# Layer-1 projection of a two-layer recurrent block: the heads' centring moved into the query and key weights

### What does this kernel compute?

```python
def _feature_map(x, gamma, beta):          # x: heads of 16 values
    mu = x.mean(-1, keepdims=True)
    var = ((x - mu) ** 2).mean(-1, keepdims=True)
    xn = (x - mu) * jax.lax.rsqrt(var + EPS_LN) * gamma + beta
    ...                                     # outer product of xn with itself

q = (hidden_states @ Wq.T).reshape(Bh, Th, H, FD)   # H = 16, FD = 16
k = (hidden_states @ Wk.T).reshape(Bh, Th, H, FD)
v = (hidden_states @ Wv.T).reshape(Bh, Th, H, HD)   # HD = 64
qf = _feature_map(q, gamma, beta)
kf = _feature_map(k, gamma, beta)

# the whole
xn = _layernorm(x);  s = _L0_attn_ref(xn, ...);  g = _silu(_L0_ffn_ref(xn, L0_ffn_rhs));  x = x + s * g
xn = _layernorm(x);  s = _L1_attn_ref(xn, ...);  g = _silu(_L1_ffn_ref(xn, ...));         x = x + s * g
```

### What was edited?

Centring moved, squares from PSUM.

The query and key weights are no longer cast during the attention stage. In the gate stage they are loaded in fp32, each head's mean over its 16 columns is subtracted in eight pieces by VectorE (tiles 6 to 13), and the bf16 result is stored to where the projection loads it. In the projection the three centring instructions and the buffers `uc` and `m32` are gone. ScalarE squares `pqk` straight from PSUM as soon as its 8 matmuls are done, ahead of the copy of `pv`; the normalisation reads `pqk` too, and only after it is the bank free.

```diff
-CAST = [... (("wo", NK * D), ("wqk2", NK * 512), ("wv2", NK * D), ("wo2", NK * D)) ...]
+CAST = [... (("wo", NK * D), ("wv2", NK * D), ("wo2", NK * D)) ...]
...
-                        if v in (20, 50) and 1 <= P <= 14:
+                        if v in (20, 50) and 1 <= P <= 12:
...
 def phase_gate(pr, t):
+        wq = pr.sbuf(ps, "c_wq", [128, NK * 512], F32)
+        wc = pr.sbuf(ps, "c_wc", [128, NK * 512], BF16)
+        wm = [pr.sbuf(ps, f"c_wm{i}", [128, 32], F32) for i in range(2)]
...
                 group(1)
+                s.dma_start(out=wq[:], in_=d["wqk2"].ap()).then_inc(q_ld, 16)
...
+                    if g == 16:
+                        s.wait_ge(q_ok, NK)
+                        s.dma_start(out=d["h_wqk2"].ap(), in_=wc[:]).then_inc(q_st, 16)
...
+                def centre(k):
+                    if k == 0:
+                        v.wait_ge(q_ld, 16)
+                    c = slice(k * 512, (k + 1) * 512)
+                    v.tensor_reduce(wm[k % 2][:], wq[:, c].rearrange("p (a b) -> p a b", b=16), AX.X, ALU.add)
+                    v.drain()
+                    v.tensor_scalar(wm[k % 2][:], wm[k % 2][:], 1.0 / 16.0, None, ALU.mult)
+                    v.drain()
+                    v.tensor_tensor(wc[:, c].rearrange("p (a b) -> p a b", b=16),
+                                    wq[:, c].rearrange("p (a b) -> p a b", b=16),
+                                    AP(wm[k % 2], 0, [[32, 128], [1, 32], [0, 16]]), ALU.subtract).then_inc(q_ok, 1)
...
                     if g >= 1:
                         update(g - 1)
+                    if 6 <= g < 6 + NK:
+                        centre(g - 6)
...
 def lin_project(...):      # TensorE
                     if g >= g0 + 2:
-                        pe.wait_ge(uc_ok, k_ - 1)
+                        pe.wait_ge(un_ok, k_ - 1)
+                    for k in range(NK):
+                        ins = pe.matmul(pqk[g % 2][:], ...)
+                    ins.then_inc(qk_ok, 1)
                     if g >= g0 + 1:
                         pe.wait_ge(v_ev, k_)
-                    for k in range(NK):
-                        pe.matmul(pqk[g % 2][:], ...)
...
                            # ScalarE
+                    a.wait_ge(qk_ok, k + 1)
+                    if k >= 1:
+                        a.wait_ge(v_ok, k)
+                    a.activation(us[:], pqk[g % 2][:], AT.Square).then_inc(us_ok, 1)
+                    if g + 3 < gend:
+                        std_of(g + 3)
                     a.wait_ge(pj_ok, k + 1)
                     ...
                     a.copy(AP(v1, ...), pv[:]...).then_inc(v_ev, 1)
-                    a.wait_ge(uc_ok, k + 1)
-                    if k >= 1:
-                        a.wait_ge(v_ok, k)
-                    a.activation(us[:], uc[g % 2][:], AT.Square).then_inc(us_ok, 1)
-                    if g + 3 < gend:
-                        std_of(g + 3)
...
                            # VectorE
-                    v.wait_ge(pj_ok, k + 1)
-                    v.tensor_reduce(m32[g % 2][:], pqk[g % 2][:]..., AX.X, ALU.add)
-                    v.drain()
-                    v.tensor_scalar(m32[g % 2][:], m32[g % 2][:], 1.0 / 16.0, None, ALU.mult)
-                    v.drain()
-                    v.tensor_tensor(uc[g % 2][:]..., pqk[g % 2][:]..., AP(m32[g % 2], ...), ALU.subtract).then_inc(uc_ok, 1)
...
                     v.tensor_tensor(un[g % 2][:]...,
-                                    uc[g % 2][:]...,
+                                    pqk[g % 2][:]...,
                                     AP(r32[g % 2], ...), ALU.mult).then_inc(un_ok, 1)
```

More of the change, by code:

```diff
@@ L27 @@
 WITEM = [(n, o) for n in ("wg", "wu", "wd") for o in range(0, 8 * INNER, WCH)]
-CAST = [(n, o) for n, w in (("wo", NK * D), ("wqk2", NK * 512), ("wv2", NK * D), ("wo2", NK * D)) for o in range(0, w, D)]
+CAST = [(n, o) for n, w in (("wo", NK * D), ("wv2", NK * D), ("wo2", NK * D)) for o in range(0, w, D)]
 RPAIR = (2, 5, 8, 11)
@@ L1136, in phase_gate @@
                                               pr.sem("c_g_ev"), pr.sem("c_a_ok"), pr.sem("c_x_ok"))
+        wq = pr.sbuf(ps, "c_wq", [128, NK * 512], F32)
+        wc = pr.sbuf(ps, "c_wc", [128, NK * 512], BF16)
+        wm = [pr.sbuf(ps, f"c_wm{i}", [128, 32], F32) for i in range(2)]
+        q_ld, q_ok, q_st = pr.sem("c_qld"), pr.sem("c_qok"), pr.sem("c_qst")
         NG = NTILE // 4
@@ L1174, in sp_prog @@
                     s.wait_ge(x_st[i], 16 * NTILE // 2)
+                s.wait_ge(q_st, 16)
             blk.sync(sp_prog)
@@ L1265, in lin_project @@
         xnT = [pr.sbuf(ps, f"e_xnT{i}_{sq}", [128, D], BF16) for i in range(2)]
-        uc = [pr.sbuf(ps, f"e_uc{i}_{sq}", [128, 512], F32) for i in range(2)]
         us = pr.sbuf(ps, f"e_us_{sq}", [128, 512], F32)
@@ L1271, in lin_project @@
         small = pr.sbuf(ps, f"e_small_{sq}", [128, 8 * NT], F32)
-        m32 = [pr.sbuf(ps, f"e_m32{i}_{sq}", [128, 32], F32) for i in range(2)]
         v32 = [pr.sbuf(ps, f"e_v32{i}_{sq}", [128, 32], F32) for i in range(2)]
@@ L1289, in lin_project @@
         xq_st = pr.sems("a_xqst", 4)
-        pj_ok, uc_ok, us_ok, v_ok, sd_ok, un_ok, ub_ok = (pr.sem("e_pj_ok"), pr.sem("e_uc_ok"), pr.sem("e_us_ok"),
+        pj_ok, qk_ok, us_ok, v_ok, sd_ok, un_ok, ub_ok = (pr.sem("e_pj_ok"), pr.sem("e_qk_ok"), pr.sem("e_us_ok"),
                                                          pr.sem("e_v32_ok"), pr.sem("e_sd_ok"), pr.sem("e_un_ok"),
@@ L1354, in project @@
                     if g >= g0 + 2:
-                        pe.wait_ge(uc_ok, k_ - 1)
+                        pe.wait_ge(un_ok, k_ - 1)
+                    for k in range(NK):
+                        ins = pe.matmul(pqk[g % 2][:], xnT[g % 2][:, k * 128:(k + 1) * 128], wqk[:, k * 512:(k + 1) * 512],
+                                        start=(k == 0), stop=(k == NK - 1))
+                    ins.then_inc(qk_ok, 1)
                     if g >= g0 + 1:
                         pe.wait_ge(v_ev, k_)
-                    for k in range(NK):
-                        pe.matmul(pqk[g % 2][:], xnT[g % 2][:, k * 128:(k + 1) * 128], wqk[:, k * 512:(k + 1) * 512],
-                                  start=(k == 0), stop=(k == NK - 1))
                     for hf in range(2):
@@ L1479, in dve_prog @@
                     k = k_of(g)
-                    v.wait_ge(pj_ok, k + 1)
-                    v.tensor_reduce(m32[g % 2][:], pqk[g % 2][:].rearrange("p (a b) -> p a b", b=16), AX.X, ALU.add)
-                    v.drain()
-                    v.tensor_scalar(m32[g % 2][:], m32[g % 2][:], 1.0 / 16.0, None, ALU.mult)
-                    v.drain()
-                    v.tensor_tensor(uc[g % 2][:].rearrange("p (a b) -> p a b", b=16),
-                                    pqk[g % 2][:].rearrange("p (a b) -> p a b", b=16),
-                                    AP(m32[g % 2], 0, [[32, 128], [1, 32], [0, 16]]), ALU.subtract).then_inc(uc_ok, 1)
                     if g + 3 < gend:
@@ L1501, in dve_prog @@
                     v.tensor_tensor(un[g % 2][:].rearrange("p (a b) -> p a b", b=16),
-                                    uc[g % 2][:].rearrange("p (a b) -> p a b", b=16),
+                                    pqk[g % 2][:].rearrange("p (a b) -> p a b", b=16),
                                     AP(r32[g % 2], 0, [[32, 128], [1, 32], [0, 16]]), ALU.mult).then_inc(un_ok, 1)
```

### Where does the old version spend its time?

One profiled execution on the slowest core, in us unless ns is written; L12 is line 12 of the kernel. 1 busy time (PEld: TensorE's weight loads), 2 busy tenths in 40 slices (PEclk: granted clock), 3 DMA queues, 4 the chain that ended last, 5 costly groups with the idle time before them and its releaser, 6 DMA issues. The chain is left out here.

```text
span 4341.2 us, 68557 instructions; the slowest of 8 cores (4280.9 to 4341.2 us)
## 1 busy us (share of the span) xinstructions
PE 3739.0 (86%) x21434; PEld 1606.7 (37%) x21434; DVE 2277.3 (52%) x3973; ACT 2056.1 (47%) x2336; POOL 629.0 (14%) x810
## 2 busy tenths in 40 slices
PE   2999498888888799496778867897999999999998
PEld 1444233333333333243323323332444444444443
DVE  3675366666666665366866367651333333333333
ACT  2666387887877789011445434452222222222221
POOL 1000112222122122001344214430000000000000
PEclk8999799999999999798868877698999999999999
DMA  9998555757657663686301131125131221321211
GB/s 213 271 289 285 197 170 165 222 161 207 190 170 216 166 193 108 164 230 206 102 18 46 56 117 39 34 59 180 54 76 54 66 76 44 76 75 45 76 51 57
DMA packets 471045, 566.75 MB, mean 131 GB/s; under 512 B 308104, under 2 KB 365448, under 8 KB 454920
## 3 DMA queue, kind: packets, MB, share of 16 engines
q1 hardware_dynamic: 438344, 429.17, 34.0%
q0 software_dynamic: 32352, 133.19, 10.7%
HBM read 346.33 MB, written 184.49 MB: 122 GB/s over the span
## 5 line engine op out<-in xcount | busy, mean ns | idle before, releaser
L930 ACT ACTIVATE b_ex<-b_sc 128x1024 bf16<-128x1024 f32 x1024 | 996.4, 1025 | 227.0 <-PE b_sc L835 102.4
L854 PE MATMUL b_oo<-b_ex,b_v 128*128 128x512 bf16 (+3 forms) x2528 | 654.3, 353 | 47.2 <-DVE b_ea L1013 45.2
L2114 DVE TENSOR_TENSOR g_gu<-g_pgu,g_sg 128x512 f32<-128x512 f32 x256 | 176.7, 691 | 621.0 <-PE g_pgu L2046 620.9
L2046 PE MATMUL g_pgu<-g_wg,g_xq 128*128 128x512 fp8e4 x2048 | 485.5, 380 | 17.0 <-DMA g_wu<-h_wu 16.4
L2046 PE MATMUL g_pgu<-g_wu,g_xq 128*128 128x512 fp8e4 x2048 | 485.0, 380 | 0.7 <-DVE g_gu L2114 0.7
L2085 ACT ACTIVATE g_sg<-g_pgu,g_sga 128x512 f32<-128x512 f32 x256 | 176.3, 689 | 631.1 <-PE g_pgu L2046 629.5
L815 PE MATMUL b_sc<-b_q,b_k 64*128 64x512 bf16 (+3 forms) x2432 | 420.5, 362 | 41.0 <-DVE b_t L947 27.9
L2059 PE MATMUL g_pd<-g_wd,g_hT 128*128 128x512 fp8e4 x2048 | 449.7, 380 | 4.9 <-DMA g_hT<-g_hq 4.9
L657 POOL COPY b_strip<-b_ex 128x320 bf16<-128x320 bf16 (+2 forms) x352 | 181.8, 517 | 896.7 <-ACT b_ex L930 873.6
L2046 PEld LDWEIGHTS g_pgu<-g_wg,g_xq 128*128 128x128 bf16 x2048 | 200.6, 98 | 260.1 <-issue 19.6
L2059 PEld LDWEIGHTS g_pd<-g_wd,g_hT 128*128 128x128 bf16 x2048 | 200.9, 98 | 248.7 <-issue 8.7
(11 more groups left out here) (223 smaller groups left out, 5233.1 us busy)
## 6 DMA issues: line engine op xcount, KB each, us to landing
h_t<-b_rsb SPq DMA_DIRECT2D x32, 768.0 KB, 7.5
b_t<-h_t SPq DMA_DIRECT2D x32, 768.0 KB, 7.2
a_x<-x SPq DMA_DIRECT2D x32, 512.0 KB, 17.0
q_w<-wg POOLq DMA_DIRECT2D x16, 1024.0 KB, 10.6
h_qk<-a_qk SPq DMA_DIRECT2D x64, 256.0 KB, 7.5
h_v<-a_v SPq DMA_DIRECT2D x16, 1024.0 KB, 14.8
q_w<-wu POOLq DMA_DIRECT2D x16, 1024.0 KB, 10.7
q_w<-wd POOLq DMA_DIRECT2D x16, 1024.0 KB, 9.3
```

Source lines behind the costliest of these rows:

```text
L854: ins = pe.matmul(o_[:, a:b], tab[:, ci * 192 + 64 * h:ci * 192 + 64 * h + 128], ex[u % NA][:, h * 512 + a:h * 512 + b], start=(v % 16 == ...
L930: a.activation(ex[u % NA][:], sc[u % 2][:], AT.Exp, scale=0.125).then_inc(ex_ok, 1)
L2046: ins = pe.matmul(pgu[bank][:], xqT[G % 2][:, k * 512 + r * 128:k * 512 + (r + 1) * 128], w_[:, k * INNER + c * 512:k * INNER + (c + 1) * ...
L2114: v.tensor_tensor(gu[:, c * 512:(c + 1) * 512], pgu[2 * (n % NB) + 1][:], sg[n % 3][:], ALU.mult).then_inc(gu_ok, 1)
```

### What were the times without the change?

| | |
|---|---|
| timed runs | 4427.73 and 4578.70 us, median 4503.22 us |
| profiled execution, own time | 4342.75 us |
| its span (slowest core) | 4341.2 us; the 8 cores 4280.9 to 4341.2 us |
| TensorE matmul busy | 3739.0 us, 86% |
| VectorE busy | 2277.3 us, 52% |
| ScalarE busy | 2056.1 us, 47% |
| GpSimd busy | 629.0 us, 14% |
| gate stage | about 1770 to 2025 us of the span |
| layer-1 projection, two sequences | from 2060 us; its last matmuls start at 2685 us |

### What was predicted before the run?

VectorE was taken to bound the layer-1 projection: 32 x 1.97 = 63 us less, some 5 us given back, about 58 us (1.3%) off the timed 4503 us, 4445 us. Predicted was 4440 us, range 4335 to 4525 us.

### Faster or slower?

The kernel now needs 1.2% less time.

The changed kernel takes 0.9879 of the time of the kernel before, 95% interval 0.985 to 0.9909. The two medians, 4503.22 and 4311.93 us, lie further apart, because the chip has a slower state that falls into either kernel's runs; the ratio compares undisturbed runs alone. The profiled execution took 4294.92 us (before: 4342.75 us). Timed again on another chip the ratio was 0.9900, 0.9875 to 0.9926.

The account below looks back on a forecast made before the run.

Parts of the forecast that it names:

- What bounds the stage: Layer-1 projection, 32 tiles a core: VectorE sets the pace at 10.20 us a tile without a wait worth naming; TensorE and ScalarE follow.
- A tile should fall to 8.23 us: Layer-1 projection: reduction, scaling and subtraction leave VectorE, 1.97 us all on the path, from 10.20 us; TensorE needs 6.65 us.
- the predicted 63 us: Layer-1 projection: 32 tiles times the 1.97 us taken off VectorE, before some 5 us are given back.
- Some 5 us given back: Loss set against the 63 us: the gate stage's load may delay a tile load, and ScalarE's order is tighter.
- The clock: TensorE in the projection: its clock should hold better than before, with about 1.6 us of idleness a tile left.
- The squares ahead of the value copy: ScalarE in the projection: squares no longer wait for centring (3.75 us before), so VectorE's next reduction should find them ready.
- The centring in the gate stage: Gate stage: eight pieces of about 1.97 us fit into VectorE's 2.12 us of idleness a tile, waiting for TensorE.
- The predicted time: Whole kernel: 4440 us predicted, range 4335 to 4525 us; about 58 us taken from the timed 4503 us gave 4445 us.

### Why was the prediction right in the total and wrong in one step?

The forecast was 58 us or 1.3% less. Measured were 1.2% on one chip and 1.0% on another, so the direction, the verdict (within 2%) and the rough size held. The main cause of the outcome: VectorE set the pace of the layer-1 projection, and taking three instructions off it shortened the 32 tiles by 39.4 us in the two projections (345.0 to 305.6 us, mean of 8 cores). It would have been 63 us, had not VectorE's 128x1024 fp32 normalisation moved into the time of a GpSimd operation, which held it up by 1.0 us in 24 of the 32 tiles.

- **What bounds the stage: right.** VectorE had no wait in a steady tile before and has none now, and TensorE now waits 1.73 us a tile for it.
- **"A tile should fall to 8.23 us": wrong, it fell to 9.25 us.** This is the step that failed. It took the durations of the remaining VectorE instructions as fixed, and asked only whether TensorE and ScalarE could follow. But an earlier start put the normalisation 1.27 us deep into GpSimd's addition of beta, and it went from 0.80 to 1.82 us. With the addition split and its larger part held until the normalisation was over, the tile took 8.25 us and the two projections 281.6 us; 345.0 us less the predicted 63 us is 282.0 us. With the addition held back in the kernel before so that it met the normalisation, the normalisation went to 2.14 us and the kernel took 1.0079 of its time (1.005 to 1.0108). The page "SBUF — State Buffer" of the Trainium skill, section "Who interferes with whom", says that VectorE and GpSimd share one pair of SBUF ports as an exclusive lock, which VectorE's two-port modes of tensor-scalar operations take and, on trn2, its reductions never do. The traces agree: the normalisation took 1.82 and 2.14 us in place of 0.80, while a reduction of the squares begun 0.13 us into the same addition kept its 0.69 us.
- **"Some 5 us given back" to the load and to ScalarE's tighter order: mis-sized.** The collision gave back 24 us. The projections' 39.4 us are 0.9% of 4343 us; that the measured total came as near the forecast as 1.2% is in part luck, since the rest lies in other stages (up to 7 us in those ahead of the gate stage), where it is no more than they vary from one execution to the next.
- **The sign was in the trace before.** GpSimd's addition ended 0.70 us ahead of the normalisation, and 1.97 us were to be taken out between them. The removed scaling of 128x32 took 0.52 us where the same operation in the gate stage, with GpSimd idle, takes 0.18 us. It was begun during GpSimd's product with gamma, ended 0.04 us after it, and so was itself held up: 0.34 of the 1.97 us taken off were such a wait.
- **The clock: right.** It was expected to hold better, with about 1.6 us of idleness left a tile. TensorE's idle time ahead of the transposes is gone from the steady tile, and the median query/key matmul went from 544 to 379 ns. Over the projections and the attention between them the granted clock rose from 0.81 to 0.88. The idle time is now 1.73 us ahead of the query/key matmuls and 1.13 us ahead of the value matmuls. The clock gave slack and not time, since TensorE waits for VectorE.
- **The squares ahead of the value copy: right in the steady tiles and short at the edges.** With the old order of TensorE and ScalarE put back, steady tiles kept 9.25 us, but the two projections took 10.3 us longer. At the end of a sequence VectorE has no more tiles to normalise, and the loop through TensorE and ScalarE sets the pace. The prediction counted 1.97 us for every tile alike and had no term for this.
- **The centring in the gate stage: right.** It was put at 1.97 us a piece and took 1.62 us of VectorE's 2.12 us of idleness a tile. The stage stayed at 229 us, and with the centring and the dropped casts alone, the projection left as before, the kernel took 0.9997 of the time (0.9972 to 1.0022). The 3 MB loaded and stored cost nothing that can be seen.
- **The predicted time** of 4440 us was reckoned from a median of 4503 us, and its own sum gives 4445 us. 0.9879 of 4503 us is 4449 us. The changed kernel's median came out at 4311.93 us, below the lower end of the range (4335 us). That gap is the starting figure's, not the mechanism's.

### What carries over to other kernels?

When instructions are taken off the engine that sets the pace, everything behind them starts earlier: lay the shortened program against the rows of the other engines and see what it will now run beside. For VectorE look at GpSimd first. In these traces fp32 tensor-scalar operations of 128x32 and 128x1024 from SBUF to SBUF waited out a GpSimd operation that had begun before them, and reductions (0.69 us) and statistics (0.68 us) did not. So GpSimd's work can be tied by a semaphore to a stretch of the latter, which brought 24 us here. And a loop bound by one engine has edges where another sets the pace; a saving per tile is not the same there.

### What did the runs show of the hardware that was not expected?

The normalisation was not slowed in proportion to the overlap but ended 0.55 us after GpSimd's operation, in two kernels with different overlaps (1.27 and 1.59 us, made longer by 1.02 and 1.34 us). A tensor-scalar operation of only 128x32 was held up too. In the kernel before, 30 of its 32 were begun during a GpSimd operation and ended 0.03 to 0.05 us after it; the two that were not took 0.18 us (min/median/max in ns):

```profile
L1483 DVE TENSOR_SCALAR e_m<-e_m x32: 182/519/1716, 2068.2 to 2690.4; 128x32 f32<-128x32 f32 x32
```

One of 128x1 kept its 0.21 us in the middle of GpSimd's addition:

```profile
2098.52 0.21 DVE L1480 TENSOR_SCALAR e_small<-e_mv,e_small 128x1 f32<-128x1 f32 x1
```

GpSimd's operations showed no loss of their own: the addition took 2.37 us with and without the normalisation beside it.
